# Negative lags of two pairs of channels computed in one block inside the second pair's convolution

## The chip, the cores and the metric

One core of a Trainium2 chip. The metric is the device time of one execution in microseconds (us), from the first to the last instruction with what lies around them. A core has TensorE (PE in the profile, matmuls; PEld its weight loads), VectorE (DVE), ScalarE (ACT), GpSimd (POOL) and SyncE (SP, here only a queue for DMAs), which run side by side and wait for each other by semaphores.

## The reference, cut to what matters

The input x is 64 batches x 64 channels x 1024 steps. First an S4-like layer: for each channel h a kernel K[h] of 1024 taps is made from 64 modes, and x is convolved with it causally, masked by a length for each batch and added to x. Then a session layer: per batch a 64 x 128 matrix, GELU, a shared 128 x 64 matrix, a time mask, and again the sum.

```python
P = dtA[:, :, None] * jnp.arange(length)
K = 2.0 * jnp.einsum('hn,hnl->hl', Ct, jnp.exp(P)).real
y = irfft(rfft(u, n=n) * rfft(K, n=n)[None], n=n)[..., :Lq] + u * D[:, None]
x = x + y * mask                                  # first layer
h = gelu(einsum('bct,bch->bht', xm, W[session]) + b, approximate=False)
x = x + (einsum('bht,hs->bst', h, W2) + b2) * tmask   # second layer
```

## The kernel before

The convolution is done on PE as a product with a Toeplitz matrix. Channels go in pairs, 32 pairs q = 4i + k (bodies i = 0 to 7, `PG` = 4 pairs in each, k = 0 to 3). For a pair, two channels h = 0, 1:

- x of the pair comes by four DMAs (`load_x`, on ACT's queue) into `xin`, is transposed by PE into `ps_t` (`transpose_x`, L943), and ACT copies it to `xf` (L599) and, rounded to fp32r, to `xh` (L608). DVE forms the rest `xl` = `xf` - `xh` (L818).
- the kernel row of a channel comes as a 128 x 1024 Toeplitz tile `wf` by DMA from `kr` (`load_w`, L372, on SP). ACT rounds it to `wh` (L630, `split_w`), DVE forms `wl` (L857).
- PE multiplies lag by lag, c = 0 to 6. The wide lags c < 5 (`SPLIT`) are three fp32r products each: `wh`,`xh`, `wl`,`xh`, `wh`,`xl` (L1007), with 512, 384, 384, 256 and 256 columns moved. The narrow lags c = 5, 6 are full fp32 products of 128 columns from `wf`, `xf` (L1004). The negative lag is an fp32 product with 64 columns of weights (`negative`, L1013) whose result stands in one half of the PSUM partitions: the upper half for h = 0, the lower for h = 1. An fp32 product has two records in the trace.
- order of a pair on PE: transposes of the next pair, in odd k the small matmul `kernels` (L950) that makes four kernel rows, wide lags of h = 0, lag 0 of h = 1, both negatives, narrow lags of h = 0, wide lags 1 to 4 of h = 1, narrow lags of h = 1.
- DVE copies the result from `ps_y` into `xin` under the mask (`keep_y`, L861, semaphore `y_done`), and SP stores it to `xcd` (`store_y`, L293).

Beside this the kernel rows of later channels are made: DVE's `angles` and `reduce` (L349 to L713), ACT's sines (`waves`, L582, L585), DVE's `factors` (L784 to L790, `e_done`), PE's `kernels`, DVE's `finish_kernels` (L812, `krow_done`), SP's `store_kernels` (L376). ACT's exponentials (`decays`, L590) serve two bodies ahead. POOL makes the masks and the weights of the second layer (L530, L537) from body 1, k = 3 on; it waits for `y_done`.

Each engine runs its own list in the order of the code; nothing plans it but semaphores. The buffers: `wf` four pairs, `wh`, `wl`, `xh`, `xl` and `ps_y` two pairs, `xf` two pairs (`xc` serves pairs 2 and 3), `xin` six. SP's order in one pair: `load_w` for the pair two on, `store_y` of the pair before, then `store_kernels` in odd k. `load_w` of an even pair waits until the kernel row is stored.

After the convolution comes the second layer: products L1089 (`hidden`), GELU on ACT (L681), products L1099 (`outputs`: 128 rows, 64 columns of weights, alternate halves of the PSUM partitions), DVE L924, POOL L561.

Of the kernel before, what the change touches and what calls it, by code (L numbers as in the profile page):

```python
# [55 lines left out]
def build_program(nc, x, len1, sid, len2, chans, log_dt, cc, log_a, a_imag, dskip, w_sess, b_sess, w2, b2, out):  # L56
# [15 lines left out]
    with ctx:  # L72
# [68 lines left out]
        def xf_of(q):  # L141

            return xc[:, q - 2, :].rearrange("p (h t) -> p h t", h=2) if 2 <= q < HELD else xf[:, q % 2]
# [124 lines left out]
        conv_done = sem("conv_done")  # L268
        y_done = sem("y_done")
# [67 lines left out]
        def pair_exists(i, k):  # L337
            return not isinstance(i, int) or PG * i + k < PAIRS

# [23 lines left out]
        def _(sp):  # L363
# [58 lines left out]
            def body1(i):  # L422
                for k in range(PG):
                    if pair_exists(i, k + 2) and not (isinstance(i, int) and i == 0 and k == 0):
                        load_w(i, k + 2)
                    if not (isinstance(i, int) and (i == 0 and k == 0 or i == BODIES - 1 and k == PG - 1)):
                        store_y(i - (k == 0), (k - 1) % PG)
                    if k % 2 == 1 and makes(i):
                        store_kernels(i * 2 + (k // 2 + AHEAD))
                    if i == 0 and k == 1:  # L430
                        for b in range(2):
                            sp.dma_start(ws[b * C:(b + 1) * C], w_sess.rearrange("s c n -> c s n")).then_inc(in_ws, 16)
                    if isinstance(i, int) and i == BODIES - 1 and k == 1:
# [42 lines left out]
        def _(pool):  # L476
# [65 lines left out]
            def body1(i):  # L542
                for k in range(PG):
                    pool.wait_ge(y_done, i * GROUP + (2 * k + 1))
                    if k == 0 and decays_left(i):
                        decay_arguments(nc.gpsimd, bass.ds(i * GROUP + 2 * GROUP, GROUP), mag_arg)
                    if i == 1 and k == PG - 1:
                        pool.wait_ge(tables_done, 1)
                        pool.wait_ge(in_sids, 16)
                        pool.wait_ge(in_ws, 32)  # L550
                    first = prepared_before(i, k)
                    for q in range(first, first + prepared_in(i, k)):
                        pick_weights(q // PG, q % PG)
                        time_mask(q)
# [11 lines left out]
        def _(act):  # L566
# [34 lines left out]
            def split_x(i, k):  # L601
                q = i * PG + k
                if q >= HELD:
                    act.wait_ge(xt_done, q + 1)
                need(act, conv_done, 2 * q - 2)
                if q >= HELD:
                    copy_x(q)
                    nc.scalar.copy(xh[:, q % 2], ps_t[:]).then_inc(xh_done, 1)  # L608
                    return
                act.wait_ge(xf_done, q + 1)  # L610
                nc.scalar.copy(xh[:, q % 2], xf_of(q)).then_inc(xh_done, 1)
# [15 lines left out]
            def split_w(i, k):  # L627
                need(act, w_loaded[(k // 2) % PG], i * 16 + (16 * (k // GROUP) + 16) - 16 * ((k // 2) % PG == 0))
                need(act, conv_done, i * GROUP + (k // 2 * 2 - 2))
                nc.scalar.copy(wh[:, k % 4, P:], wf[:, k % GROUP, P:]).then_inc(wh_done, 1)  # L630
# [10 lines left out]
            def body1(i):  # L641
                for k in range(PG):
                    if pair_exists(i, k + 3) and i + k > 0:
                        load_x(i, k + 3)
                    if pair_exists(i, k + 1):
                        if i + k > 0:
                            split_x(i, k + 1)
                        split_w(i, 2 * (k + 1))
                        if k % 2 == 0 and makes(i) and i + k > 0:
                            waves(i * 2 + (k // 2 + AHEAD))  # L650
                        split_w(i, 2 * (k + 1) + 1)
# [8 lines left out]
                    if k == 2 and decays_left(i):  # L660
# [25 lines left out]
        def _(dve):  # L686
# [198 lines left out]
            def body1(i):  # L885
                for k in range(PG):
# [4 lines left out]
                    if pair_exists(i, k + 1):  # L891
# [3 lines left out]
                        if i + k < 2:  # L895
# [7 lines left out]
                    if pair_exists(i, k + 1) and i + k > 1:  # L903
                        split_w(i, 2 * (k + 1) + 1)
                    keep_pair(i, k)
# [26 lines left out]
        def _(pe):  # L932
# [55 lines left out]

            def conv(i, k):
                xs = k % 2  # L990
# [4 lines left out]
                def lags(w, n, c, duos):  # L995
                    own = w[:, n, :].rearrange("p (m v t) -> p m v t", v=2, t=P)
                    return own[:, (c + 1) // 2:(c + 1) // 2 + duos, (c + 1) % 2, :]

                def duo_product(h, c):
                    duos = (CH - c) // 2  # L1000
                    dst = ps_y[:, 2 * (k % 2) + h, 0:duos * P].rearrange("p (m t) -> p m t", t=P)
                    cols = slice(c * B, (c + 2) * B) if h == 0 else slice((CH - 2 - c) * B, (CH - c) * B)
                    if c >= SPLIT:
                        return nc.tensor.matmul(dst, xf_of(i * PG + k)[:, h, cols], lags(wf, 2 * k + h, c, duos),  # L1004
                                                start=False, stop=(c == CH - 2))
                    for t, (w, v) in enumerate(((wh, xh), (wl, xh), (wh, xl))):
                        last = nc.tensor.matmul(dst, v[:, xs, h, cols], lags(w, (2 * k + h) % 4, c, duos),  # L1007
                                                start=(c == 0 and t == 0), stop=False)
                    return last

                def negative(h):
                    first = slice(0, B) if h == 0 else slice((CH - 1) * B, CH * B)
                    nc.tensor.matmul(  # L1013
                        ps_y[(1 - h) * B:(2 - h) * B, 2 * (k % 2) + h, :].rearrange("p (m t) -> p m t", t=P),
                        xf_of(i * PG + k)[:, h, first], lags(wf, 2 * k + h, -1, DUOS), start=False, stop=False)

                if i + k == 0:
                    for h in range(2):
                        pe.wait_ge(wl_odd, h + 1)
                        for c in (0, 2, 4):  # L1020
                            duo_product(h, c)
                        pe.wait_ge(wl_done, h + 1)
                        for c in (1, 3):
                            duo_product(h, c)
                        negative(h)
                        for c in range(SPLIT, CH - 1):
                            last = duo_product(h, c)
                        last.then_inc(conv_done, 1)
                    return
                pe.wait_ge(wl_done, i * GROUP + (2 * k + 1))  # L1030
                for c in range(SPLIT):
                    duo_product(0, c)
# [3 lines left out]
                duo_product(1, 0)  # L1036
                for h in range(2):
                    negative(h)
                for c in range(SPLIT, CH - 1):
                    last = duo_product(0, c)  # L1040
                last.then_inc(conv_done, 1)
                for c in range(1, CH - 1):
                    last = duo_product(1, c)
                last.then_inc(conv_done, 1)
# [89 lines left out]
```

## Time and profile before

| | |
|---|---|
| median of 3 runs | 409.29 us (408.92 to 409.98) |
| profiled execution | 408.63 us, of which the span is 406.9 |
| busy PE, PEld | 387.5 us (95%), 268.4 (66%) |
| busy DVE, ACT, POOL | 282.1 (69%), 242.7 (60%), 240.6 (59%) |
| DMA | 102.15 MB, mean 251 GB/s |
| mean granted TensorE clock | 0.997 |

The span begins with 20 us of setup, the convolution runs from there to 276 us, the second layer to the end. Busy shares are means over both stages. Matmul records overlap, since each is shown with its way through the array: the time that a product takes from PE is the distance between its start and the next start, not its duration.

### The profile page before, as it was taken

How to read it: one execution, taken by the hardware profiler on the slowest of the kernel's cores; microseconds unless marked ns; L12 is line 12 of the kernel's file. 1: busy time of each engine (PE TensorE's matmuls, PEld its weight loads, DVE VectorE, ACT ScalarE, POOL GpSimd, SP SyncE). 2: the span in 40 equal slices, each digit the busy share in tenths (PEclk: the TensorE clock that was granted, in tenths of full speed). 3: DMA queues.
4: the chain of work that ended last, by engine and by line, in shares of the span. 5: the costliest groups of instructions: out<-in, count | busy, mean ns of one | idle time of the engine just before them, and what ended most of it. 6: DMA issues, size and time to landing. Idle time of an engine off the chain costs nothing.

```text
span 406.9 us, 6960 instructions
## 1 busy us (share of the span) xinstructions
PE 387.5 (95%) x2304; PEld 268.4 (66%) x2304; DVE 282.1 (69%) x529; ACT 242.7 (60%) x353; POOL 240.6 (59%) x208
## 2 busy tenths in 40 slices
PE   2799999999999999999999999998999999999994
PEld 1678787878888887888788878874343343433441
DVE  6889779788888989988989887450344443344434
ACT  5965653854755657637556543533677667776671
POOL 6301001035487778787888878863566677666776
PEclk9999999999999999999999999999999999999998
DMA  5589999889789789899797897935979898999725
GB/s 113 161 250 311 293 272 288 275 201 351 214 241 323 222 258 307 233 287 277 230 322 223 239 331 225 237 74 166 327 214 308 259 309 263 291 297 279 260 103 208
DMA packets 94433, 102.15 MB, mean 251 GB/s; under 512 B 9158, under 2 KB 78286, under 8 KB 94398
## 3 DMA queue, kind: packets, MB, share of 16 engines
q1 hardware_dynamic: 61838, 85.55, 68.4%
q10 hardware_dynamic: 32560, 16.16, 14.8%
q8 instruction: 19, 0.31, 0.3%
q14 instruction: 16, 0.13, 0.1%
HBM read 67.77 MB, written 33.85 MB: 250 GB/s over the span
## 4 chain that ended last, share of the span: by engine, by line
PE 89%; ACTq 3%; ACT 3%; issue 1%; POOL 1%; DVE 1%; DMA 1%; POOLq 0%; DVEq 0%
PE ps_y L1007 36%; PE ps_y L1089 11%; PE ps_t L1099 10%; PE ps_y L1004 8%; PE ps_y L1013 8%; PE ps_t L943 6%; PE ps_k L1089 4%; PE ps_k L1099 3%; ACTq L300 1%; POOL xin L561 1%; ACTq L572 1%; PE ps_y L943 1%; PE ps_k L950 1%; PE ps_k L974 1%; DMA xc<-xin 1%
## 5 line engine op out<-in xcount | busy, mean ns | idle before, releaser
L1007 PE MATMUL ps_y<-wh,xh 128*128 128x384 f32 (+2 forms) x320 | 109.5, 342 | 0.0
L1007 PE MATMUL ps_y<-wl,xh 128*128 128x384 f32 (+2 forms) x320 | 104.3, 326 | 0.0
L1007 PE MATMUL ps_y<-wh,xl 128*128 128x384 f32 (+2 forms) x320 | 104.1, 325 | 0.0
L530 POOL TENSOR_SCALAR tmask<-row_t,cols 128x1024 uint8<-128x1024 f16 x32 | 102.1, 3190 | 3.1
L599 ACT COPY xf<-ps_t 128x1024 f32<-128x1024 f32 x28 | 28.5, 1018 | 94.4 <-PE ps_t L943 94.4
L537 POOL TENSOR_TENSOR wb<-ws,cols 64x128 f32<-64x128 f32 x64 | 40.3, 630 | 63.5 <-DVE xin L861 35.8
L857 DVE TENSOR_TENSOR wl<-wf,wh 128x896 fp32r<-128x896 f32 x62 | 70.7, 1147 | 2.8 <-ACT wh L630 2.4
L681 ACT ACTIVATE wf<-ps_y,cols 128x512 f32<-128x512 f32 (+1 forms) x104 | 62.6, 684 | 14.1 <-PE ps_y L1089 13.6
L1007 PEld LDWEIGHTS ps_y<-wh,xl 128*128 128x128 f32 x320 | 60.1, 188 | 2.7
L1007 PEld LDWEIGHTS ps_y<-wl,xh 128*128 128x128 f32 x320 | 60.4, 189 | 1.4
L1007 PEld LDWEIGHTS ps_y<-wh,xh 128*128 128x128 f32 x320 | 60.3, 188 | 1.5
L630 ACT CAST wh<-wf 128x896 fp32r<-128x896 f32 x62 | 56.7, 946 | 3.4 <-DMA wf<-kr 3.2
L818 DVE TENSOR_TENSOR xl<-xf,xh 128x1024 fp32r<-128x1024 f32 x30 | 40.6, 1354 | 25.0 <-ACT xh L608 24.8
L561 POOL TENSOR_TENSOR xin<-xin,xc 128x512 f32<-128x512 f32 (+1 forms) x38 | 41.3, 1099 | 25.1 <-DVE xin L924 25.1
L924 DVE SCALAR_TENSOR_TENSOR xin<-ps_t,b_col,tmask 128x512 f32<-128x512 f32 (+1 forms) x52 | 38.6, 745 | 23.4 <-PE ps_t L1099 20.6
L861 DVE COPY_PREDICATED xin<-keep,ps_y 128x512 f32<-128x512 int32 x64 | 45.2, 740 | 8.6 <-PE ps_y L1004 8.1
L561 POOL TENSOR_TENSOR xin<-xin,wl 128x512 f32<-128x512 f32 (+1 forms) x38 | 40.9, 1091 | 16.6 <-DVE xin L924 16.6
L1099 PE MATMUL ps_t<-wf,w_s 128*64 128x512 f32 (+1 forms) x208 | 48.7, 589 | 0.0
L1004 PEld LDWEIGHTS ps_y<-wf,xf 128*128 128x128 f32 x240 | 31.5, 190 | 25.2 <-issue 25.2
L924 DVE SCALAR_TENSOR_TENSOR xin<-ps_k,b_col,tmask 128x256 f32<-128x256 f32 x25 | 12.1, 483 | 50.7 <-PE ps_k L1099 50.7
L681 ACT ACTIVATE wf<-ps_k,cols 128x256 f32<-128x256 f32 x50 | 21.0, 471 | 33.4 <-PE ps_k L1089 33.4
L1004 PE MATMUL ps_y<-wf,xf 128*128 128x128 f32 x240 | 39.6, 288 | 0.0
(153 smaller groups left out, 464.1 us busy)
## 6 DMA issues: line engine op xcount, KB each, us to landing
wf<-kr SPq DMA_DIRECT2D x31, 1024.0 KB, 7.2
xcd<-xin SPq DMA_DIRECT2D x126, 128.0 KB, 5.7
out<-xin SPq DMA_DIRECT2D x31, 512.0 KB, 5.2
xin<-in_x ACTq DMA_DIRECT2D x116, 128.0 KB, 5.7
wl<-xcd SPq DMA_DIRECT2D x16, 512.0 KB, 4.8
xc<-xcd SPq DMA_DIRECT2D x14, 512.0 KB, 4.4
xin<-in_x SPq DMA_DIRECT2D x12, 128.0 KB, 3.1
wf<-kr SPq DMA_DIRECT2D x4, 256.0 KB, 4.4
```

The source lines that it names most:

```text
L530: nc.gpsimd.tensor_scalar(tmask[:, q, :], row_t[:], cols[:, q, 3:4], None, ALU.is_lt).then_inc(tmask_done, 1)
L561: nc.gpsimd.tensor_tensor(z[:, q % ZRING, own], z[:, q % ZRING, own], xc_of(q)[:, own], ALU.add).then_inc(out_done, 1)
L630: nc.scalar.copy(wh[:, k % 4, P:], wf[:, k % GROUP, P:]).then_inc(wh_done, 1)
L681: nc.scalar.activation(hid_of(n, b), hid_bank(n, b), ACT.Gelu, bias=cols[:, pieces[n].q, b:b + 1]).then_inc(hid_done, 1)
L818: nc.vector.tensor_tensor(xl[:, k % 2], xf_of(q), xh[:, k % 2], ALU.subtract).then_inc(xl_done, 1)
L857: nc.vector.tensor_tensor(wl[:, k % 4, P:], wf[:, k % GROUP, P:], wh[:, k % 4, P:], ALU.subtract).then_inc(wl_done, 1)
L861: nc.vector.copy_predicated(xin[:, (i * PG + k // 2) % XRING, k % 2].rearrange("p m t -> p (m t)"), keep[:, k % 2], ps_y[:, k % 4, ::-1]). ...
L924: nc.vector.scalar_tensor_tensor(z[:, q % ZRING, own], out_bank(n), b2_col[:], tmask[:, q, own], ALU.add, ALU.mult).then_inc(z_done, 1)
L1004: return nc.tensor.matmul(dst, xf_of(i * PG + k)[:, h, cols], lags(wf, 2 * k + h, c, duos), start=False, stop=(c == CH - 2))
L1007: last = nc.tensor.matmul(dst, v[:, xs, h, cols], lags(w, (2 * k + h) % 4, c, duos), start=(c == 0 and t == 0), stop=False)
L1089: last = nc.tensor.matmul(hid_bank(n, b), wb[rows, q, :], xc_of(q)[rows, own], start=True, stop=True)
L1099: last = nc.tensor.matmul(out_bank(n)[b * C:(b + 1) * C], w2_s[:], hid_of(n, b), start=True, stop=True)
```

## The change

- `leads(i, k)`: even pairs 2, 4, ... 28. `follows(i, k)`: the odd pair after each of them.
- A leading pair computes only its wide lags, both channels one after the other, and then increments the new semaphore `main_done`. Its negatives and narrow lags are left for the next pair.
- A following pair computes lag 0 of both channels, then the four negatives (both of the leading pair and both of its own), then `kernels`, the narrow lags of the leading pair, its own wide lags 1 to 4 of both channels and its narrow lags.
- Pairs 0, 1, 30 and 31 keep their form; they too increment `main_done`.
- `xf` must now live one pair longer: its ring has three places, the third in `xc`.
- What waited for the end of a convolution to overwrite `xh` or `wh` waits for `main_done`; POOL waits for it too, in place of `y_done`.
- DVE keeps a leading pair's result in the following pair, after `finish_kernels`; in even k both weight splits come before `factors`.
- ACT: in even k the sines come after the second weight split; in a following pair `load_x` comes after the splits; `decays` moves from k = 2 to k = 3.
- SP: in a following pair `store_kernels` comes before `store_y`.

The diff, cut to its core:

```diff
@@ xf_of
-            return xc[:, q - 2, :].rearrange("p (h t) -> p h t", h=2) if 2 <= q < HELD else xf[:, q % 2]
+            if 2 <= q < HELD or q % 3 == 2:
+                return xc[:, q - 2 if q < HELD else 2, :].rearrange("p (h t) -> p h t", h=2)
+            return xf[:, q % 3]
@@
+        def leads(i, k):
+            return k % 2 == 0 and 2 <= i * PG + k < PAIRS - 2
+        def follows(i, k):
+            return k % 2 == 1 and leads(i, k - 1)
@@ SP, body1
+                    if follows(i, k) and makes(i):
+                        store_kernels(i * 2 + (k // 2 + AHEAD))
                     if not (isinstance(i, int) and (i == 0 and k == 0 or i == BODIES - 1 and k == PG - 1)):
                         store_y(i - (k == 0), (k - 1) % PG)
-                    if k % 2 == 1 and makes(i):
+                    if k % 2 == 1 and makes(i) and not follows(i, k):
@@ POOL, body1
-                    pool.wait_ge(y_done, i * GROUP + (2 * k + 1))
+                    pool.wait_ge(main_done, i * PG + k + 1)
@@ ACT, split_x and split_w
-                need(act, conv_done, 2 * q - 2)
                 if q >= HELD:
+                    act.wait_ge(conv_done, 2 * q - 4)
                     copy_x(q)
+                    act.wait_ge(main_done, q - 1)
...
-                need(act, conv_done, i * GROUP + (k // 2 * 2 - 2))
+                need(act, main_done, i * PG + k // 2 - 1)
@@ ACT, body1
-                    if pair_exists(i, k + 3) and i + k > 0:
+                    if pair_exists(i, k + 3) and i + k > 0 and not follows(i, k):
                         load_x(i, k + 3)
...
                         split_w(i, 2 * (k + 1))
+                        split_w(i, 2 * (k + 1) + 1)
                         if k % 2 == 0 and makes(i) and i + k > 0:
                             waves(i * 2 + (k // 2 + AHEAD))
-                        split_w(i, 2 * (k + 1) + 1)
...
-                    if k == 2 and decays_left(i):
+                    if pair_exists(i, k + 3) and follows(i, k):
+                        load_x(i, k + 3)
+                    if k == PG - 1 and decays_left(i):
@@ DVE, body1
-                        if i + k < 2:
+                        if i + k < 2 or k % 2 == 0:
                             split_w(i, 2 * (k + 1) + 1)
...
-                    if pair_exists(i, k + 1) and i + k > 1:
+                    if follows(i, k):
+                        keep_pair(i, k - 1)
+                    if pair_exists(i, k + 1) and i + k > 1 and k % 2 == 1:
                         split_w(i, 2 * (k + 1) + 1)
-                    keep_pair(i, k)
+                    if not leads(i, k):
+                        keep_pair(i, k)
@@ PE
+            def narrow(i, k, h):
+                for c in range(SPLIT, CH - 1):
+                    last = duo_product(i, k, h, c)
+                last.then_inc(conv_done, 1)
...
+                if leads(i, k):
+                    for h in range(2):
+                        pe.wait_ge(wl_done, i * GROUP + (2 * k + h + 1))
+                        for c in range(SPLIT):
+                            last = duo_product(i, k, h, c)
+                    last.then_inc(main_done, 1)
+                    return
+                if follows(i, k):
+                    for h in range(2):
+                        pe.wait_ge(wl_done, i * GROUP + (2 * k + h + 1))
+                        duo_product(i, k, h, 0)
+                    for n in (k - 1, k):
+                        for h in range(2):
+                            negative(i, n, h)
+                    if makes(i):
+                        kernels(i * 2 + (k // 2 + AHEAD))
+                    for h in range(2):
+                        narrow(i, k - 1, h)
+                    for h in range(2):
+                        for c in range(1, SPLIT):
+                            last = duo_product(i, k, h, c)
+                        if h == 1:
+                            last.then_inc(main_done, 1)
+                        narrow(i, k, h)
+                    return
@@ PE, body1
-                    if k % 2 == 1 and makes(i) and i + k > 1:
-                        kernels(i * 2 + (k // 2 + AHEAD))
                     conv(i, k)
```

## Rows read from the trace of the kernel before

**Rows 1.** The page, the chain that ended last: share of each engine.
```profile
PE 89%; ACTq 3%; ACT 3%; issue 1%; POOL 1%; DVE 1%; DMA 1%; POOLq 0%; DVEq 0%
```

**Rows 2.** Busy us (and records) by stretch: span, PE, PEld, DVE, ACT, POOL; clock, DMA, GB/s.
```profile
76.00:252.00 176.00, 176.00 (x1124) 146.39 (x1124) 153.31 (x257) 101.83 (x123) 125.71 (x87) 1.00 0.91 265
```

**Rows 3.** PE in order of time: start us, us, line, operation, tiles, records.
```profile
125.03 0.61 PE L1004 MATMUL ps_y<-wf,xf 128*128 128x128 f32 x4
125.47 1.04 PE L943 MATMUL ps_t<-ident,xin 128*128 128x128 f32 x8
126.34 0.39 PE L950 MATMUL ps_k<-e 128*128 128x128 f32 x2
...
129.27 0.40 PE L1007 MATMUL ps_y<-wl,xh 128*128 128x512 f32 x1
129.51 0.39 PE L1007 MATMUL ps_y<-wh,xl 128*128 128x512 f32 x1
129.83 0.65 PE L1013 MATMUL ps_y<-wf,xf 128*64 128x512 f32 x2
130.31 0.60 PE L1013 MATMUL ps_y<-wf,xf 128*64 128x512 f32 x2
130.84 0.71 PE L1004 MATMUL ps_y<-wf,xf 128*128 128x128 f32 x4
...
131.56 0.34 PE L1007 MATMUL ps_y<-wl,xh 128*128 128x384 f32 x1
...
131.92 0.33 PE L1007 MATMUL ps_y<-wh,xh 128*128 128x384 f32 x1
...
133.59 1.04 PE L943 MATMUL ps_t<-ident,xin 128*128 128x128 f32 x8
...
149.59 0.38 PE L943 MATMUL ps_t<-ident,xin 128*128 128x128 f32 x2
```

**Rows 4.** PE in the second layer, a run of products in alternate halves (four stretches).
```profile
332.66 0.60 PE L1099 MATMUL ps_t<-wf,w_s 128*64 128x512 f32 x2
333.09 0.60 PE L1099 MATMUL ps_t<-wf,w_s 128*64 128x512 f32 x2
...
333.95 0.60 PE L1099 MATMUL ps_t<-wf,w_s 128*64 128x512 f32 x2
334.48 0.49 PE L1089 MATMUL ps_k<-wl,wb 64*128 64x256 f32 x2
```

**Rows 5.** PE at the `kernels` matmul of pair 5; in brackets the idle time before.
```profile
61.74 0.49 PE L950 MATMUL ps_k<-e 128*128 128x128 f32 x2 [0.27 <-DVE e L790]
```

**Rows 6.** PE's start of an even pair; DVE's splits in it; DVE's last factor in another.
```profile
85.61 0.27 PE L943 MATMUL ps_t<-ident,xin 128*128 128x128 f32 x1
...
88.80 1.76 DVE L818 TENSOR_TENSOR xl<-xf,xh 128x1024 fp32r<-128x1024 f32 x1 [0.79 <-ACT xh L608]
90.48 1.08 DVE L857 TENSOR_TENSOR wl<-wf,wh 128x896 fp32r<-128x896 f32 x1
...
156.84 1.17 DVE L790 TENSOR_TENSOR e<-wave,mag 128x128 f32<-128x128 f32 x1
```

**Rows 7.** ACT's and DVE's weight splits over the whole run: duration ns min/median/max.
```profile
L630 ACT CAST wh<-wf x62: 922/950/957, 27.4 to 265.1; 128x896 fp32r<-128x896 f32 x62
...
L857 DVE TENSOR_TENSOR wl<-wf,wh x62: 1076/1085/1951, 28.3 to 267.4; 128x896 fp32r<-128x896 f32 x62
```

**Rows 8.** DVE and SP in order of time; last, the landing of the weight loads.
```profile
131.01 0.83 DVE L812 TENSOR_TENSOR krow<-ps_k,dplace 32x32 f32<-32x32 f32 x4
...
141.90 1.35 DVE L861 COPY_PREDICATED xin<-keep,ps_y 128x512 f32<-128x512 int32 x2
...
142.65 2.58 SPq L293 DMA_DIRECT2D xcd<-xin  x4
...
DMA to landing us min/median/max: 6.2/7.2/10.5
```

More of the change, by code:

```diff
@@ L268, in build_program @@
         conv_done = sem("conv_done")
+        main_done = sem("main_done")
         y_done = sem("y_done")
@@ L604, in split_x @@
                     act.wait_ge(xt_done, q + 1)
-                need(act, conv_done, 2 * q - 2)
                 if q >= HELD:
+                    act.wait_ge(conv_done, 2 * q - 4)
                     copy_x(q)
+                    act.wait_ge(main_done, q - 1)
                     nc.scalar.copy(xh[:, q % 2], ps_t[:]).then_inc(xh_done, 1)
                     return
+                need(act, main_done, q - 1)
                 act.wait_ge(xf_done, q + 1)
@@ L982, in _, with lags, duo_product, negative @@
             idle_products(4)
+            def lags(w, n, c, duos):
+                own = w[:, n, :].rearrange("p (m v t) -> p m v t", v=2, t=P)
+                return own[:, (c + 1) // 2:(c + 1) // 2 + duos, (c + 1) % 2, :]
+            def duo_product(i, k, h, c):
+                duos = (CH - c) // 2
+                dst = ps_y[:, 2 * (k % 2) + h, 0:duos * P].rearrange("p (m t) -> p m t", t=P)
+                cols = slice(c * B, (c + 2) * B) if h == 0 else slice((CH - 2 - c) * B, (CH - c) * B)
+                if c >= SPLIT:
+                    return nc.tensor.matmul(dst, xf_of(i * PG + k)[:, h, cols], lags(wf, 2 * k + h, c, duos),
+                                            start=False, stop=(c == CH - 2))
+                for t, (w, v) in enumerate(((wh, xh), (wl, xh), (wh, xl))):
+                    last = nc.tensor.matmul(dst, v[:, k % 2, h, cols], lags(w, (2 * k + h) % 4, c, duos),
+                                            start=(c == 0 and t == 0), stop=False)
+                return last
+            def negative(i, k, h):
+                first = slice(0, B) if h == 0 else slice((CH - 1) * B, CH * B)
+                nc.tensor.matmul(
+                    ps_y[(1 - h) * B:(2 - h) * B, 2 * (k % 2) + h, :].rearrange("p (m t) -> p m t", t=P),
+                    xf_of(i * PG + k)[:, h, first], lags(wf, 2 * k + h, -1, DUOS), start=False, stop=False)
+            def narrow(i, k, h):
+                for c in range(SPLIT, CH - 1):
+                    last = duo_product(i, k, h, c)
+                last.then_inc(conv_done, 1)
             def conv(i, k):
-                xs = k % 2
                 pe.wait_ge(xl_done, i * PG + (k + 1))
@@ L994, in conv @@
                 need(pe, y_done, i * GROUP + (2 * k - 2))
[L995 to L1015, printed above, removed]
                 if i + k == 0:
@@ L1020, in conv @@
                         for c in (0, 2, 4):
-                            duo_product(h, c)
+                            duo_product(i, k, h, c)
                         pe.wait_ge(wl_done, h + 1)
                         for c in (1, 3):
[L1024 to L1028, printed above, removed]
+                            last = duo_product(i, k, h, c)
+                        if h == 1:
+                            last.then_inc(main_done, 1)
+                        negative(i, k, h)
+                        narrow(i, k, h)
[20 more added lines that the diff above has]
+                        for c in range(1, SPLIT):
+                            last = duo_product(i, k, h, c)
+                        if h == 1:
+                            last.then_inc(main_done, 1)
+                        narrow(i, k, h)
                     return
@@ L1031, in conv @@
                 for c in range(SPLIT):
-                    duo_product(0, c)
+                    duo_product(i, k, 0, c)
                 if i == 0 and k == 1:
@@ L1035, in conv @@
                 pe.wait_ge(wl_done, i * GROUP + (2 * k + 2))
-                duo_product(1, 0)
+                duo_product(i, k, 1, 0)
                 for h in range(2):
[L1038 to L1044, printed above, removed]
+                    negative(i, k, h)
+                narrow(i, k, 0)
+                for c in range(1, SPLIT):
+                    last = duo_product(i, k, 1, c)
+                last.then_inc(main_done, 1)
+                narrow(i, k, 1)
             def body1(i):
```

## The prediction

> **What bounds the kernel now.** I read the chain of waits first: of what ended last, 89% is TensorE (PE) work [rows 1]. Next the table by stretch: from 76 to 252 us PE is busy for 176.00 of 176.00 us at a granted clock of 1.00, VectorE (DVE) for 153.31, and the DMA engines for 0.91 of the time [rows 2]. So in the convolution PE is the bound, with DVE and DMA close behind. Then PE's own order of time: the transposes that open an even pair start at 133.59, those of the next even pair at 149.59 [rows 3]. Two pairs take 16.00 us, and PE waits for nobody inside. I call an even pair L (it will lead) and the odd pair after it F. What matters below is the pitch, the distance between two starts, since the recorded durations overlap.
>
> In that order of time one place is slower than its work. The two negative products of a pair are written to different halves of the PSUM partitions, and the trace shows them running at the same time: two records start together at 129.83, the next two at 130.31. The seams around them cost time [rows 3]:
> - into them: the last 512-column product starts at 129.51 and they at 129.83, 0.32 us where such a product otherwise takes 0.24 (129.27 to 129.51): 0.08 lost;
> - the first two records: 0.48; the last two until the next kind of matmul (130.84): 0.53;
> - out of them: from 130.84 to the second 384-column product at 131.56 is 0.72, where the four narrow records need 0.44 (125.03 to 125.47) and one 384-column product 0.18 (131.56 to 131.92 are two): 0.10 lost.
>
> A pair pays 0.08 + 0.48 + 0.53 + 0.10 = 1.19 us for its negatives, a couple L + F 2.38 us.
>
> **The merge.** After the change the four negative products of L and F stand in one block inside F. How four pairs of records in one such block behave is not to be seen in the convolution, but the output stage has a run of products of the same shape (128 rows, 64 columns of weights, 512 moved, alternate halves): they start at 332.66, 333.09, then 333.95, and the next kind starts at 334.48 [rows 4]. So inside a run each step takes 0.43, and only the last takes 0.53. The merged block then costs 0.08 + 0.48 + 0.43 + 0.43 + 0.53 + 0.10 = 2.05, and 2.38 - 2.05 = 0.33 us is saved per couple. The couples are the even pairs 2, 4, ... 28, that is 14: 14 x 0.33 = 4.6 us.
>
> The nearest rows bound this. If a step between the negatives of two pairs costs 0.53 instead of 0.43 (new weights), on each of the two steps that are now inside, the saving is 0.13; if a first step in a run costs 0.43 too, it is 0.38. I take 0.33, since the run of rows 4 loads weights before every record as this one does.
>
> The Trainium skill ("TensorE: Matmul & The Clock Gate", Part 3 on packing small matmuls) speaks against it: it says that a weight load overlaps a running matmul only when the two use different row groups, and all four negatives here use the same rows. By that rule each step would pay for its load. The steps of 0.43 in rows 4 do not agree: 0.43 is what is left of a step when no load is exposed. It remains the first rival below.
>
> **The other seams.** The block of transposes of F's body now follows a 256-column product instead of narrow ones. No row shows that exact change, but narrow products follow a 256-column one at the usual 0.12 pitch, and transposes follow narrow ones at the end of their 0.44 [rows 3]. I take 0, between 0 and the 0.10 of a seam. The small `kernels` matmul (two records, 126.34) stood between transposes and convolution and now stands between negatives and narrow products; it costs 0.22 either way. `main_done` is one more semaphore increment per pair on a product that is issued anyway: 0.
>
> One stall should go. At 61.74 PE had been idle 0.27 us for DVE's factors, which the `kernels` matmul of pair 5 wants early in F [rows 5]. After the change it wants them after six products and the negatives (about 0.24 x 6 + 0.08 + 1.87 = 3.4 us later in F, while L is shorter by 2.1). I count 0.3.
>
> **What the shifted work needs.** The couple becomes lopsided. L loses its negatives and narrow products: 0.87 of transposes and 30 products (6 at 0.24, 12 at 0.18, 12 at 0.12: 5.0), 5.8 us instead of 7.9. F takes 9.9. All that is fed to F must be ready 2.1 us sooner.
>
> - *DVE, second weight split of F.* F wants it after its transposes and three 512-column products, at L + 5.8 + 0.87 + 0.71 = L + 7.4. The first split ended at the latest (of the 13 such bodies) at 91.56, in one that began at 85.61, L + 5.95 [rows 6]; a second one behind it, 1.09 [rows 7], ends at L + 7.0: hidden, with 0.4 us to spare at the worst. This is why the change moves it before the factors. Without the cover it would cost PE what it is late.
> - *DVE, factors.* They and ScalarE's (ACT) sines move behind that split, by 0.95. The latest of before ended at 158.01 in the body of 149.59, L + 8.4 [rows 3, 6], now L + 9.4. `kernels` wants them at F + 4.3 = L + 10.1. Hidden, 0.7 to spare.
> - *DVE, keeping L's results.* Both copies come after `finish_kernels` in F and delay F's second split of the pair after; that one is wanted 3.3 us into the next pair. F's own copies may then end up to 1.7 us into the next L, since the angles' 1.5 us fit before L + 3.2, where DVE waits for ACT's half of x anyway (88.80, released by `xh`) [rows 6]. Hidden.
> - *ACT.* `load_x` goes behind the splits in F, the sines behind the second split in L, the exponentials from body 2 to body 3. Queued behind them are only copies that wait for the transposes. Four x transfers leave 2 to 4 us later for a pair that is used two bodies on. POOL waits for `main_done` instead of `y_done`; its masks have no reader before the last stage.
> - *SP queue.* In F the kernel row is stored ahead of L's results, and both are later by some 3 us. Behind them stands the weight load for the pair two on.
>
> **Sum.** 4.6 + 0.3 = 4.9 us. The profiled execution took 408.63 (span 406.9 and 1.7 around it), 0.66 under the median of 409.29. Saved time carries through, since the last stage starts when the convolution ends: 409.3 - 4.9 = 404.4 us.
>
> **Rivals.**
> 1. *The merged block saves only its outer seams* (weights of a new pair exposed at each step). 14 x 0.13 + 0.3 = 2.1 us: 407.2. Against it rows 4; for it that the run there repeats one set of weights. Chance 0.10.
> 2. *DVE is late for F.* A weight split took 1.09 in the middle but up to 1.95 [rows 7], 0.86 more, while GpSimd works beside it. One such hit on top of L + 7.0 gives L + 7.9, 0.5 us after PE wants it. If half of the 11 couples with masks suffer it, 2.7 us go back: 407.1. The Trainium skill ("SBUF — State Buffer", two separate sides) says that the loser of the shared port waits for the other's whole instruction; the longest split above bounds that here to 0.9 us. Chance 0.10.
> 3. *A circle through the weight load, slower.* The load for the next L stands on SP behind the store of L's results; these wait for DVE, which waits for the load of one couple before. The round: ACT's copy 0.95, split 1.09 [rows 7], `finish_kernels` 0.83, two copies 1.35, from their end (143.25) to the end of the four issues (145.23) 1.98, landing 7.2 (6.2 to 10.5) [rows 8]: 13.4 us, against 15.67 for PE. Hidden while a landing takes under 9.5; beyond 9.8 the kernel is slower than before. With 10.0 for each, the couple takes 16.2, 13 x 0.2 = 2.6 us more than before: 411.9. For it: the DMA engines are busy 0.91 of the time and the transfers of L's results, the x of two pairs and the weights now bunch at the end of F. Chance 0.10, with another 0.08 that it or DVE's lateness just eats the gain (within 0.3%).
>
> **How the numbers follow.** Forecast 404.4 with chance 0.62, its own range 403.3 (0.38 a couple, all seams at the better end) to 405.8. Rivals 1 and 2: 0.20, both faster. Faster by over 0.3% (1.2 us, about what a measurement of this kernel tells from no change): 0.82; within: 0.08; slower: 0.10. The range goes from 403.3 to 407.6, which takes in rivals 1 and 2 and leaves out the rest.
>
> **What would show it.** In the changed profile, in order of time on PE: eight records of negatives in a row with pitches 0.48, 0.43, 0.43, 0.53; even bodies of 5.8 us, odd ones of 9.9, together 15.7; the span of the convolution shorter by 4.6 to 5. Rival 1 shows as pitches of 0.5 inside the block. Rival 2 shows as PE idle before a product with `wl`, released by DVE, in F. Rival 3 shows as ACT waiting for the DMA of `wf` at each F, and then PE. The prediction is wrong if odd and even bodies together stay at 16.0.

## The result

The changed kernel takes 403.41 us (median of 4 runs, 402.53 to 404.25) beside 409.27 (408.92 to 409.98) for the kernel before: a ratio of 0.9853, 95% interval 0.9839 to 0.9868. Timed again beside other kernels it took 402.95 (402.56 to 403.25, 5 runs), ratio 0.9845 (0.9826 to 0.9865). The forecast was 404.4 with 403.3 to 407.6 around it. The sign was right; the gain is 5.9 to 6.3 us where 4.9 was forecast. 0.9853 of 409.29 is 403.27, just below the range, and the second measurement lies 0.35 below it.

The profiled execution took 403.33 us, span 401.6, 5.3 less than before. The page of the changed kernel, busy time by engine and the chain that ended last, beside [rows 1]:

```profile
PE 382.1 (95%) x2304; PEld 270.2 (67%) x2304; DVE 281.6 (70%) x529; ACT 242.9 (60%) x353; POOL 230.1 (57%) x208
...
PE 89%; DMA 3%; ACT 2%; DVE 1%; POOL 1%; ACTq 1%; issue 1%; SPq 0%; POOLq 0%; DVEq 0%
```

PE has the same 2304 matmul records and 5.4 us less to do; it is still 89% of the chain. The table by stretch of the changed kernel (columns as in [rows 2]) shows PE busy without a gap here too, at a granted clock of 1.00:

```profile
76.00:244.00 168.00, 168.00 (x1098) 144.27 (x1097) 150.17 (x255) 101.27 (x122) 119.48 (x88) 1.00 1.01 275
```

The block of four negatives in PE's order of time, from the last product before it to the narrow ones behind, and then the starts of the next three bodies (beside [rows 3]). The lines come from narrow stretches; those with x4 begin with the pair of records that started first:

```profile
123.51 0.39 PE L1020 MATMUL ps_y<-wh,xl 128*128 128x512 f32 x1
123.83 0.65 PE L1026 MATMUL ps_y<-wf,xf 128*64 128x512 f32 x2
...
124.31 1.03 PE L1026 MATMUL ps_y<-wf,xf 128*64 128x512 f32 x4
...
124.74 1.03 PE L1026 MATMUL ps_y<-wf,xf 128*64 128x512 f32 x4
...
125.17 0.60 PE L1026 MATMUL ps_y<-wf,xf 128*64 128x512 f32 x2
125.69 0.49 PE L969 MATMUL ps_k<-e 128*128 128x128 f32 x2
126.02 1.06 PE L1017 MATMUL ps_y<-wf,xf 128*128 128x128 f32 x8
...
131.33 1.04 PE L962 MATMUL ps_t<-ident,xin 128*128 128x128 f32 x8
...
137.10 1.03 PE L962 MATMUL ps_t<-ident,xin 128*128 128x128 f32 x8
...
146.94 1.04 PE L962 MATMUL ps_t<-ident,xin 128*128 128x128 f32 x8
```

The steps are 0.48, 0.43, 0.43 and 0.52: first as in the blocks of before, then as in the run of the second layer [rows 4]. The way in is 0.32, as before. The way out has moved to the `kernels` matmul: its two records take 0.33 until the narrow ones start, 0.11 more than two narrow records. L takes 5.77 us, F 9.84, a couple 15.61 (16.00 before).

### The profile page after: what moved, and what is told of

Read it like the earlier page. It is cut to its first block, busy times and chain, and to the rows that moved or that the text cites. A ratio compares the mean times of both kernels' runs of the same rounds, so it can differ in the third digit from the quotient of the medians.

```text
span 401.6 us, 6960 instructions
## 1 busy us (share of the span) xinstructions
PE 382.1 (95%) x2304; PEld 270.2 (67%) x2304; DVE 281.6 (70%) x529; ACT 242.9 (60%) x353; POOL 230.1 (57%) x208
## 4 chain that ended last, share of the span: by engine, by line
PE 89%; DMA 3%; ACT 2%; DVE 1%; POOL 1%; ACTq 1%; issue 1%; SPq 0%; POOLq 0%; DVEq 0%
PE ps_y L1020 38%; PE ps_y L1136 11%; PE ps_t L1146 11%; PE ps_y L1026 7%; PE ps_y L1017 7%; PE ps_t L962 6%; PE ps_k L1136 4%; PE ps_k L1146 3%; DMA wf<-kr 2%; PE ps_k L969 1%; POOL xin L573 1%; DMA xc<-xin 1%; ACTq L584 1%; DMA kr<-krow 1%; DVE wl L873 0%
## 5 line engine op out<-in xcount | busy, mean ns | idle before, releaser
L542 POOL TENSOR_SCALAR tmask<-row_t,cols 128x1024 uint8<-128x1024 f16 x32 | 96.9, 3027 | 3.2
L549 POOL TENSOR_TENSOR wb<-ws,cols 64x128 f32<-64x128 f32 x64 | 33.6, 525 | 75.1 <-issue 32.6
L644 ACT CAST wh<-wf 128x896 fp32r<-128x896 f32 x62 | 55.5, 948 | 5.5 <-DMA wf<-kr 5.5
L943 DVE SCALAR_TENSOR_TENSOR xin<-ps_t,b_col,tmask 128x512 f32<-128x512 f32 (+1 forms) x52 | 38.6, 745 | 23.2 <-PE ps_t L1146 20.5
L611 ACT COPY xf<-ps_t 128x1024 f32<-128x1024 f32 x19 | 19.3, 1018 | 57.3 <-PE ps_t L962 57.1
L834 DVE TENSOR_TENSOR xl<-xf,xh 128x1024 fp32r<-128x1024 f32 x21 | 29.4, 1401 | 12.5 <-ACT xh L621 12.4
L367 POOL TENSOR_TENSOR mag<-par,exps 128x512 f32<-128x512 f32 x7 | 9.1, 1295 | 45.9 <-PE ps_y L1020 43.0
L962 PE MATMUL ps_t<-ident,xin 128*128 128x128 f32 x240 | 32.1, 278 | 1.9 <-DMA xin<-in_x 1.9
```

Source lines behind the costliest of these rows:

```text
L542: nc.gpsimd.tensor_scalar(tmask[:, q, :], row_t[:], cols[:, q, 3:4], None, ALU.is_lt).then_inc(tmask_done, 1)
L549: nc.gpsimd.tensor_tensor(wb[own, pair, :], ws[own, bass.ds(own_sid, 1), :], cols[own, pair, 2:3].to_broadcast([C, 1, HID]), ALU.mult).the ...
L943: nc.vector.scalar_tensor_tensor(z[:, q % ZRING, own], out_bank(n), b2_col[:], tmask[:, q, own], ALU.add, ALU.mult).then_inc(z_done, 1)
L962: last = nc.tensor.transpose(to_ps[:, h, to * P:(to + 1) * P], xin[:, slot, h, m, :], ident[:])
```

## The experiments

### One block or two

`e_control` is the changed kernel itself, `e_split` puts the four negatives back into two blocks and leaves everything else:

```diff
-                    for n in (k - 1, k):
-                        for h in range(2):
-                            negative(i, n, h)
+                    for h in range(2):
+                        negative(i, k - 1, h)
                     ...                              # kernels, narrow lags of pair k - 1
+                    for c in range(1, SPLIT):
+                        duo_product(i, k, 0, c)
                     for h in range(2):
-                        ...                          # wide lags, main_done and narrow lags of h
+                        negative(i, k, h)
+                    narrow(i, k, 0)
+                    ...                              # wide lags, main_done and narrow lags of h = 1
```

> The changed kernel once more, unaltered, timed beside the others. Every theory expects what its first runs gave: about 403.4 us, 0.985 of the kernel before, couples of 15.61 us.

> The changed kernel with its four negatives in two blocks again: the leading pair's two after both lags 0 as now, the following pair's two only after its wide lags of h = 0. All buffers, waits and the order of the other engines stay as in the changed kernel. Theory 1 (the gain is the seams of a block of half-width products, paid once instead of twice): a couple takes 15.61 + 0.37 = 15.98 us, the whole 14 x 0.37 = 5.2 us more than the changed kernel, about 408.6, level with the kernel before. Rival (the gain comes from the new order of the other engines or of the transposes): a couple stays at 15.61 and the whole at 403.4.

`e_control` took 402.95 us, as said above, with couples of 15.61. `e_split` took 408.18 us (407.93 to 409.15), ratio 0.9974 (0.9961 to 0.9987). PE in order of time in `e_split`, from one F's start to the next F's start, through F's two blocks:

```profile
123.22 1.03 PE L962 MATMUL ps_t<-ident,xin 128*128 128x128 f32 x8
...
125.56 1.08 PE L1026 MATMUL ps_y<-wf,xf 128*64 128x512 f32 x4
126.57 0.49 PE L969 MATMUL ps_k<-e 128*128 128x128 f32 x2
126.90 1.06 PE L1017 MATMUL ps_y<-wf,xf 128*128 128x128 f32 x8
129.64 1.08 PE L1026 MATMUL ps_y<-wf,xf 128*64 128x512 f32 x4
130.65 0.71 PE L1017 MATMUL ps_y<-wf,xf 128*128 128x128 f32 x4
...
139.18 1.03 PE L962 MATMUL ps_t<-ident,xin 128*128 128x128 f32 x8
```

Each block costs 1.01 again and the couple 139.18 - 123.22 = 15.96. So 0.35 of the 0.39 that this couple gained is the merged block, and 0.04 came with the other order. (Over all couples the gain is 0.38 in the mean.) `e_split` keeps 14 x 0.04 and the stall of pair 5, which it has lost too, 1.1 us together; measured beside the kernel before it is 1.0 us faster. The rival, that the order of the other engines brings the gain, is out.

### The negatives alone

Both kernels without the negatives of pairs 1 to 31:

```diff
-                for h in range(2):
-                    negative(h)
```

> The kernel before without its negative products in pairs 1 to 31 (left out, so their part of the result is missing). Theory from the seams: a couple falls from 15.99 by 2 x 1.21 = 2.42 to 13.57 us, as long as PE stays the bound; DVE was busy 13.9 of 16 us, so I expect it, or the circle of the weight load (13.4), to begin to bind, and couples of 13.6 to 14.3.

> The changed kernel without its negative products in pairs 1 to 31 (left out, so their part of the result is missing). If the gain lies in the negatives and their seams alone, it is no faster than the kernel before without them: couples of 13.5 to 14.3 us in both. If something else in the new order saves PE time, this one stays ahead by that.

They took 395.35 us (394.33 to 396.36) and 394.42 (393.78 to 395.06), ratios 0.966 (0.960 to 0.972) and 0.964 (0.960 to 0.968), not to be told apart. Their totals say little more, since PE waits in both. The couple of pairs 28 and 29 makes no kernel rows, and PE waits for nothing in it in any of the four kernels, so that it is the cleanest measure. Starts of transposes at its beginning and end, in the kernel before, the changed one, and these two without negatives:

```profile
245.54 1.04 PE L943 MATMUL ps_t<-ident,xin 128*128 128x128 f32 x8
...
261.29 1.04 PE L943 MATMUL ps_t<-ident,xin 128*128 128x128 f32 x8
```

```profile
240.69 1.04 PE L962 MATMUL ps_t<-ident,xin 128*128 128x128 f32 x8
...
256.07 1.04 PE L962 MATMUL ps_t<-ident,xin 128*128 128x128 f32 x8
```

```profile
233.45 1.04 PE L943 MATMUL ps_t<-ident,xin 128*128 128x128 f32 x8
...
246.79 1.04 PE L943 MATMUL ps_t<-ident,xin 128*128 128x128 f32 x8
```

```profile
233.82 1.04 PE L962 MATMUL ps_t<-ident,xin 128*128 128x128 f32 x8
...
247.15 1.04 PE L962 MATMUL ps_t<-ident,xin 128*128 128x128 f32 x8
```

That is 15.75, 15.38, 13.34 and 13.33 us. Four negatives cost 2.41 us in two blocks and 2.05 in one, and the rest of the couple is the same to 0.01. In the other couples the expectation of a next bound came true: from 76 to 230 us PE is busy for 144.35 of 154 us without the negatives. Who waited for whom in the kernel before without negatives, 60 to 240 us (us in total, times, longest):

```profile
PE ps_k L950 <- DVE e L790: 14.3, 8, 4.7
```

So behind PE the factors on DVE are next: with the negatives gone altogether, 9.65 of 154 us are idle on PE, nearly all of it for them. In the changed kernel without negatives PE waits for the factors (7.0 us in 60 to 240) and for the weight splits (4.8 us), both on DVE.

### The order inside the block

```diff
-                    for n in (k - 1, k):
-                        for h in range(2):
+                    for h in range(2):
+                        for n in (k - 1, k):
                             negative(i, n, h)
```

> The changed kernel with another order inside the block of four: both negatives of h = 0 (upper half of the PSUM partitions), then both of h = 1 (lower half), so that neighbours no longer alternate. Theory A (PE looks ahead over several products and pairs whatever goes to different halves): the block stays at 1.86 us, the couple at 15.61, the whole at 403.4. Theory B (products start in order, so a product of the other half must be the next one or the one after it): only the middle ones overlap, the eight records take 6 or 7 steps of 0.43 instead of 4, the couple takes 0.9 to 1.3 us more, the whole 416 to 421.

403.36 us (403.13 to 403.67), ratio 0.9854 (0.9832 to 0.9876). PE in order of time:

```profile
124.06 1.94 PE L1026 MATMUL ps_y<-wf,xf 128*64 128x512 f32 x8
125.93 0.49 PE L969 MATMUL ps_k<-e 128*128 128x128 f32 x2
```

1.87 us for the eight records, in four steps that begin with two records each: theory A. Two products for the upper half in a row do not keep those for the lower half from running beside them. That it is two products that run together, and not the two records of one, is seen in pair 0, whose two negatives stand alone. Here the first of them in the changed kernel:

```profile
28.34 1.07 PE L1026 MATMUL ps_y<-wf,xf 128*64 128x512 f32 x2
29.34 0.71 PE L1017 MATMUL ps_y<-wf,xf 128*128 128x128 f32 x4
```

One product alone takes 1.00 us, two for different halves 1.01 (130.84 - 129.83 in [rows 3]).

### What the moved work hides

Two moves were priced by taking them back, one at a time: DVE's factors before the second split in even pairs (`e_dve_late`), and `kernels` behind F's transposes (`e_kernels_first`).

```diff
-                        if i + k < 2 or k % 2 == 0:
+                        if i + k < 2:
                             split_w(i, 2 * (k + 1) + 1)
...
-                    if pair_exists(i, k + 1) and i + k > 1 and k % 2 == 1:
+                    if pair_exists(i, k + 1) and i + k > 1:
```

> The changed kernel with DVE's order of before in even pairs: factors first, then the second weight split. It prices the cover that the prediction gave to this move. Theory: F wants the split at L + 7.3; in the changed kernel the sines end at L + 5.5 and the factors at L + 7 to 8.5, so the split would end at L + 8.2 to 9.5 and PE waits 0.9 to 2.1 us in each of the 13 couples that make kernel rows: the whole 12 to 27 us more, 415 to 430, with PE idle before a product of wl, released by DVE. Rival (there is more room than the rows say): below 406.

```diff
-                    if makes(i):                     # in conv, behind the block of negatives
-                        kernels(i * 2 + (k // 2 + AHEAD))
...
                         transpose_x(i, k + 1)
+                    if follows(i, k) and makes(i):
+                        kernels(i * 2 + (k // 2 + AHEAD))
                     conv(i, k)
```

> The changed kernel with the kernels matmul where it was before, behind F's transposes instead of behind the negatives. Theory: it then wants the factors at L + 5.8 + 0.9 = L + 6.7, and they end at L + 8.5 (139.81 in the body of 131.33) or later, so PE waits 1.8 us or more in each of 13 couples: at least 23 us more, 427 or above. Rival (the moved matmul only followed the block and hides nothing): 403.4.

422.96 us (422.06 to 423.87), ratio 1.034 (1.028 to 1.039), and 436.49 (436.00 to 436.98), ratio 1.067 (1.064 to 1.070). PE in F of each; in brackets the idle time and who ended it:

```profile
129.32 0.50 PE L1020 MATMUL ps_y<-wh,xh 128*128 128x512 f32 x1 [2.16 <-DVE wl L873]
```

```profile
132.91 0.49 PE L969 MATMUL ps_k<-e 128*128 128x128 f32 x2 [2.16 <-DVE e L806]
```

Both waits appear where the expectation put them: 19.5 and 33 us more than the changed kernel, over 13 couples 1.5 and 2.5 us in each. The first lies in the range of its expectation (12 to 27), the second above its floor of 23. Not all of it is waiting. Behind some of the waits the granted clock of PE falls from 1.00 to 0.50 (1.2 GHz) for about 3 us. `e_kernels_first` behind the wait above, in the columns of [rows 2]:

```profile
134.00:136.00 2.00, 2.00 (x7) 1.16 (x7) 1.87 (x6) 0.47 (x1) 2.00 (x1) 0.50 0.72 197
```

What that costs two bodies of F of `e_dve_late` show, both with 1.74 us of idle time in brackets: 11.85 us where the clock stayed at 1.00, 13.51 where it fell, 1.7 more. It fell in one F of `e_dve_late` and in four of `e_kernels_first`, some 1.7 and 6.5 us of their totals.

Without one of these moves the merge would have been a change for the worse, by 14 us or by 27.

### The start and GpSimd's wait

Against the forecast the changed kernel's profile has a wait near the start. PE, DVE and POOL there:

```profile
30.64 0.47 PE L1020 MATMUL ps_y<-wh,xh 128*128 128x512 f32 x1 [0.58 <-DVE wl L873]
```

```profile
28.57 2.93 DVE L873 TENSOR_TENSOR wl<-wf,wh 128x896 fp32r<-128x896 f32 x2 [0.71 <-ACT wh L644]
```

```profile
28.50 1.04 POOL L367 TENSOR_TENSOR mag<-par,exps 128x512 f32<-128x512 f32 x1 [11.70 <-PE ps_y L1020]
```

`main_done` of pair 0 comes earlier than `y_done`, so GpSimd's decay arguments start at 28.50 (32.33 before), and DVE's two splits take 2.93 us instead of 2.10. The experiment gives GpSimd its old wait:

```diff
-                    pool.wait_ge(main_done, i * PG + k + 1)
+                    pool.wait_ge(y_done, i * GROUP + (2 * k + 1))
```

> The changed kernel with one wait undone: GpSimd waits for y_done as before, not for main_done. Theory (GpSimd's first decay arguments now start at 28.50 us, on top of the weight split of DVE that starts at 28.57 and takes 1.93 instead of 1.09, for which PE then waits 0.58 us at 30.64): the split takes 1.09 again, PE's wait there is gone, the whole is 0.5 us faster than the changed kernel, 402.9. Rival (the stall is a late landing of the first weight load): PE still waits about 0.5 us there and the whole stays at 403.4.

403.15 us (402.56 to 404.87), ratio 0.9854 (0.9832 to 0.9876): no different from the control. DVE in it:

```profile
28.27 2.09 DVE L873 TENSOR_TENSOR wl<-wf,wh 128x896 fp32r<-128x896 f32 x2 [0.78 <-ACT wh L644]
```

The collision is gone, as expected, but nothing arrives. The control shows why: it has the collision (two splits in 2.95 us from 28.17) and no wait on PE. Its first split and GpSimd:

```profile
28.17 1.09 DVE L873 TENSOR_TENSOR wl<-wf,wh 128x896 fp32r<-128x896 f32 x1 [0.38 <-ACT wh L644]
```

```profile
28.35 1.82 POOL L367 TENSOR_TENSOR mag<-par,exps 128x512 f32<-128x512 f32 x1 [11.54 <-PE ps_y L1020]
```

Here DVE began first, its first split took the usual 1.09, GpSimd's instruction took 1.82 and only the second split, which PE wants later, was long (1.94). In the changed kernel's profile the weights came later (ACT's copy began at 27.59, here at 27.19), GpSimd began 0.07 before the first split, and that split took 1.92. The other profiles agree: of the eight with GpSimd's early start PE waits 0.58 us in the three where GpSimd began first (the changed kernel, `e_split`, `e_same_half`) and not at all there in the five where DVE did (`e_control`, `e_dve_late`, `e_kernels_first`, `e_lead30`, `e_after_no_neg`). From the transposes at 20 us to those of pair 4 at 42 the three need 23.0 to 23.2 us, the first four of the five 22.2 to 22.4: an execution in which GpSimd is first loses 0.6 to 0.9 us. How often that is stays open.

### Pairs 30 and 31 as a 15th couple

```diff
-            return k % 2 == 0 and 2 <= i * PG + k < PAIRS - 2
+            return k % 2 == 0 and 2 <= i * PG + k < PAIRS
```

> The changed kernel with pairs 30 and 31 as a 15th couple. Theory (every couple saves 0.38 us on PE): the last couple takes 0.38 us less and the whole 402.6 to 403.0 beside 403.0 to 403.4 of the changed kernel. Rival (the result of pair 30 now leaves some 5 us later, and the second layer starts later for it): the stage after the convolution, 145.4 us from the last transposes to the end, grows by as much or more, and the whole stays or gets slower.

`e_all_three` adds to this GpSimd's old wait and pair 0's two negatives in one block.

> The changed kernel with the 15th couple, GpSimd's wait on y_done, and pair 0's two negatives, which each stood alone between wide and narrow products, in one block. Theory: 0.4 us for the couple; in pair 0 PE saves about 1.2 us by rows 3 (two seams and two steps), but pair 1 wants weights whose load, copy and split end at 30.1 to 30.6 us in every run so far, so that at most some tenths arrive: the whole 402.3 to 402.8, PE idle about 1 us at the first product of pair 1. Rival (pair 1 is not bound by its weights): 401.5.

408.29 us (407.30 to 409.65, 12 runs), ratio 0.997 (0.9949 to 0.9991), and 407.72 (406.99 to 408.40), ratio 0.995 (0.9931 to 0.9969): five us lost. The rival was right. The queue of ACT and PE's first wait in the second layer, in the control and then in `e_lead30`:

```profile
262.39 5.48 ACTq L303 DMA_DIRECT2D xc<-xin  x8
...
272.33 0.54 ACTq L303 DMA_DIRECT2D xc<-xin  x1
```

```profile
273.70 1.99 PE L1136 MATMUL ps_y<-xc,wb 64*128 64x512 f32 x8 [0.85 <-DMA xc<-xin]
```

```profile
267.95 6.37 ACTq L303 DMA_DIRECT2D xc<-xin  x8
...
278.76 0.53 ACTq L303 DMA_DIRECT2D xc<-xin  x1
```

```profile
279.53 4.90 PE L1136 MATMUL ps_y<-xc,wb 64*128 64x512 f32 x12 [4.94 <-DMA xc<-xin]
```

ACT's queue moves pair 30's result in eight DMAs, which take 5.5 to 6.4 us to issue. With pair 30 as leader they begin 5.6 us later, 3.6 of them by the new order (the transposes of pair 31 start at 257.20 here and at 255.22 in the control), and the moves of pair 31, last in that queue, wait behind the eight. They end at 279.3 instead of 272.9, and PE waits 4.94 us instead of 0.85. `e_all_three` has the same wait, 4.90. The granted clock falls during it and stays at 0.50 until 283.7; in the columns of [rows 2]:

```profile
280.00:282.00 2.00, 2.00 (x6) 0.78 (x5) 0.00 (x0) 0.35 (x1) 0.00 (x0) 0.50 0.40 39
```

Counted from the transposes of pair 31, the second layer starts 3.9 us later, and from its first product to the end the profile is 1.3 longer: 5.1 of the 5.3 us.

The other 2.0 us by which this execution is behind at 257.20 are waits of another kind. The code there is that of the changed kernel, and yet PE waited for DVE in two bodies of F:

```profile
60.22 0.50 PE L1020 MATMUL ps_y<-wh,xh 128*128 128x512 f32 x1 [0.78 <-DVE wl L873]
...
92.92 0.49 PE L1020 MATMUL ps_y<-wh,xh 128*128 128x512 f32 x1 [0.66 <-DVE wl L873]
```

```profile
57.22 2.94 DVE L873 TENSOR_TENSOR wl<-wf,wh 128x896 fp32r<-128x896 f32 x2
```

The two splits took 2.94 us beside GpSimd instead of 2.09 (again at 89.93), and the two bodies are 1.06 and 0.92 longer than in the changed kernel. This is the forecast's rival 2, in one execution; it was the slowest but one of the twelve.

The last kernel keeps GpSimd's old wait and pair 0's block, without the 15th couple:

```diff
+                    for h in range(2):
                         negative(i, k, h)
+                    for h in range(2):
                         narrow(i, k, h)
```

> The changed kernel with GpSimd's wait on y_done and pair 0's two negatives in one block, without the 15th couple. Theory: pair 1 stays bound by the load, copy and split of its weights, so that PE idles some 0.6 us before its first product and 0.2 us arrive at most: 402.8 to 403.3, not to be told from the changed kernel. Rival: PE's 1.2 us arrive, 402.0.

402.28 us (401.89 to 402.96, 6 runs), ratio 0.9820 (0.9787 to 0.9852): between theory and rival, some 0.7 us under the control's 402.95, though the two intervals overlap, so that a gain is not shown. It has the lowest median of the kernels that leave nothing out. Its profile shows no wait of PE before pair 1, against the expectation: the weights came earlier there (ACT's copy at 25.92). `e_all_three`, with the same block, has that wait (0.60 us). From the transposes at 20 us to those of pair 4 this kernel takes 21.04 us, the control 22.29, but they start 0.83 later, so that little of the 1.25 is seen in the profiled execution (402.45 beside 402.61).

## Why the prediction was right or wrong

**What bounds: right.** PE, alone, from end to end of the convolution, before and after.

**The merged block: mechanism right, size 0.05 us a couple too small.** This term of the sum is the step that failed: 14 x 0.33 = 4.6 us forecast, 14 x 0.38 = 5.3 measured. The steps inside the block were as [rows 4] had them. What I read low was the cost before: 2.38 us for two blocks, put together from distances that the rows give to 0.01 us, where the couples with and without negatives give 2.41 (the cost of the one block, 2.05, came out as forecast); and the merge gave 0.02 more than the 2.41 - 2.05 = 0.36 of the block. The rest of a couple I had taken as unchanged; `e_split` shows 0.04 in it in couples with a `kernels` matmul and 0.02 in the couple without; which distance it comes from was not found. The range's better end also had 0.38 a couple, but from a first step of 0.43 that did not come (it is 0.48): that the numbers agree is luck. Nor do the terms named for that end give 403.3: 409.3 - 14 x 0.38 - 0.3 is 403.7.

**The other seams: right.** Transposes behind a 256-column product cost nothing: the couple without negatives is as long in either order.

**The stall of pair 5: right that it goes, too small.** I counted the 0.27 us of [rows 5] in brackets. The body of pair 5 was 69.54 - 60.43 = 9.11 us before, 0.99 over the usual 8.12, and is 0.46 over the usual after. The 0.46 is no stall: it is a small matmul that stands behind the narrow products of this body in both kernels. In the changed one it is

```profile
68.44 0.43 PE L1103 MATMUL ps_k<-onehot,bs 8*128 8x64 f32 x2
```

So the whole stall went, and it was 0.53. With the block's 14 x 0.05 = 0.7 this second term, 0.3 forecast, makes up what the sum was short, about 1 us. The bracket counts only from where the modelled end of the record before lies, and transposes are shown longer than they hold PE.

**What is fed to F: right.** All the covers held in the profiles of the changed kernel and of the control, with DVE busy for 150 of 168 us, and the two taken away cost PE a wait each, as the forecast's reason for the moves had it. DVE kept the pace there though one split still took 1.95 us. The worst case had 0.4 us to spare by the forecast, and `e_lead30` shows an execution in which that was not enough. (A body of L is 5.77 us; the terms of the forecast add up to 5.9, not to the 5.8 it wrote.)

**Rival 1 (seams inside the block): out,** by the steps of 0.43 and by `e_split`. **Rival 2 (DVE late for F): not in the changed kernel's profile,** with 0.2 us of such waits in 168 us, **but real:** twice in the profiled execution of `e_lead30`, 2.0 us together. **Rival 3 (the circle): not reached;** the load for the next L was issued at 131.65, 0.3 us into the body, and the median landing rose from 7.2 to 7.6 us, below the 9.5 from which it would bind. Single landings took up to 10.1; ACT waited for one in these 168 us, 0.3 us, and PE for none.

**Unforeseen:** GpSimd's earlier start, where I wrote only of masks without a reader and did not ask what it would collide with. It costs 0.6 to 0.9 us, and only in executions where GpSimd begins before the split.

**The sum.** 14 x 0.38 + 0.53 = 5.9 us, and 409.27 - 5.9 = 403.4, as first measured. That it agrees to 0.1 is partly luck: the second measurement gives 6.3, and the runs do not settle the 0.4 between them. The two profiled executions differ by 5.3 only, since the one of before was a short one (span 406.9, where the 17 timed later beside the experiments have a median of 407.5) and the changed one had the wait at the start.

## What to carry to other kernels

Products that use half the array's columns cost two for the price of one side by side (1.01 us beside 1.00 here), but a block of them has a price at its ends; with an equal number of products for each half, count the blocks too, and gather them if a neighbour's work can wait in its own buffers. Such a move shifts deadlines more than it shifts work: list for each producer the new deadline against its latest time in the trace, and move what misses it. At the end of a stage the same move can cost ten times what it gives (5.3 us for 0.4 here), because the result that comes late blocks a queue of DMAs that others stand behind. And when a semaphore lets an engine start earlier, ask which instruction of another engine it will then begin ahead of.

## What the runs showed of the hardware

- A block of half-width fp32 products costs 0.08 us on the way in, about 0.10 on the way out and 0.1 in its last step, beyond steps of 0.43 us for 512 columns on either half; the four seams of two blocks and of one differ by 0.36 us.
- PE pairs products for different halves also when two for the same half stand next to each other (1.87 us for four, 1.86 in alternate order). The Trainium skill ("TensorE: Matmul & The Clock Gate", Part 3) lists that weight loads overlap a running matmul only in other row groups, and beside it allows a load into the background weight buffer. The trace does not agree with the first. All products here use the same rows. The 384-column products start every 0.18 us [rows 3], and a weight load of theirs takes 188 ns in the changed kernel's profile, so their loads must overlap running products:

```profile
L1020 PEld LDWEIGHTS ps_y<-wh,xh 128*128 128x128 f32 x320 | 60.3, 188 | 3.1 <-issue 0.7
```

  The steps of 0.43 in the blocks show no sign of an exposed load either, though no run has such a step without one.
- DVE's split of 1.09 us takes 1.95 at most beside GpSimd, though GpSimd's mask takes about 3 us. Of GpSimd's instruction and the split that met at 28 us, the one that began first kept its time in all eight profiles (1.04 or 1.09 us), and the other took longer (1.1 to 1.8 us, or 1.8 to 1.9).
- Around some waits of PE the granted clock fell from 1.00 to 0.50 (from 276.9 to 283.7 us at the wait of 4.94 in `e_lead30`, from 133.5 to 136.7 behind the 2.16 in `e_kernels_first`), and around others, as behind the 2.43 of the same kernel, it did not.
- The DMA engines were busy 1.01 of the time at 275 GB/s after, 0.91 at 265 before [rows 2], and PE waited for no load.
